# Graph network: four buffers in place of two for the attention rows, and the bias issued first

### What is the reference?

```python
N = 10000; E = 10000; D = 512; H = 8; L = 2
for l in range(L):
    q = ((x @ Wq[l].T + bq[l]) * scaling).reshape(n, H, DH)
    k = (x @ Wk[l].T).reshape(n, H, DH)
    v = (x @ Wv[l].T).reshape(n, H, DH)
    scores = jnp.einsum('ehd,ehd->eh', q[tgt], k[srcidx])
...
    agg = jax.ops.segment_sum(w[:, :, None] * v[srcidx], tgt, num_segments=n)
    attn = agg.reshape(n, D) @ Wo[l].T + bo[l]
    x = _batchnorm(x + attn, g1[l], beta1[l])
    ff = jax.nn.relu(x @ W1[l].T + b1[l]) @ W2[l].T + b2[l]
    x = _batchnorm(x + ff, g2[l], beta2[l])
```

### What was edited?

The tile `attn_rows` gets four buffers in place of two, with a pair of semaphores for each. SyncE issues the bias first, then the loads of four groups, and the load of group g from then on waits for group g-4. TensorE reads buffer g % 4; PSUM keeps its two sets of banks. VectorE and ScalarE do what they did.

```diff
--- before.py
+++ after.py
@@ -1973,13 +1973,13 @@
 
     nc = chip.nc
     bias_col = sb("bo_col", [128, KC])
-    rows = sb("attn_rows", [PARTS, 2, GROUP, D])
+    rows = sb("attn_rows", [PARTS, 4, GROUP, D])
     first, first_mv = sb("first_stats", [128, KC, 6]), sb("first_mv", [128, KC, 2])
     squares = sb("squares", [128, 2, GROUP * PARTS])
     psT = [ps(f"psT_x{b}", KC, [128, GROUP * PARTS]) for b in range(2)]
     agg_t = tiles_of(T.agg[0:N, :])
     done, adone = chip.sem("dve_done"), chip.sem("act_done")
-    rows_in, rows_free = chip.sem2("rows_in"), chip.sem2("rows_free")
+    rows_in, rows_free = ([chip.sem(f"{name}_{n}") for n in range(4)] for name in ("rows_in", "rows_free"))
     psT_ready, psT_free, summed = chip.sem("psT_ready"), chip.sem("psT_free"), chip.sem("summed")
 
     def cols(g):
@@ -1989,30 +1989,30 @@
 
         @block.sync
         def _(sp):
-            for b in range(2):
-                rows_dma(sp, rows[:, b], agg_t[:, b * GROUP:(b + 1) * GROUP], rows_in[b])
             sp.dma_start(bias_col[:], bias).then_inc(chip.sem("bias_in"), 16)
-            for g in range(2, GROUPS):
-                sp.wait_ge(rows_free[g % 2], 1)
-                sp.sem_inc(rows_free[g % 2], -1)
-                rows_dma(sp, rows[:, g % 2], agg_t[:, g * GROUP:(g + 1) * GROUP], rows_in[g % 2])
-            for b in range(2):
-                sp.wait_ge(rows_free[b], 1)
-                sp.sem_inc(rows_free[b], -1)
+            for n in range(4):
+                rows_dma(sp, rows[:, n], agg_t[:, n * GROUP:(n + 1) * GROUP], rows_in[n])
+            for g in range(4, GROUPS):
+                sp.wait_ge(rows_free[g % 4], 1)
+                sp.sem_inc(rows_free[g % 4], -1)
+                rows_dma(sp, rows[:, g % 4], agg_t[:, g * GROUP:(g + 1) * GROUP], rows_in[g % 4])
+            for n in range(4):
+                sp.wait_ge(rows_free[n], 1)
+                sp.sem_inc(rows_free[n], -1)
 
         @block.tensor
         def _(pe):
             for g in range(GROUPS):
                 b = g % 2
-                pe.wait_ge(rows_in[b], ROWS_DMA)
-                pe.sem_inc(rows_in[b], -ROWS_DMA)
+                pe.wait_ge(rows_in[g % 4], ROWS_DMA)
+                pe.sem_inc(rows_in[g % 4], -ROWS_DMA)
                 for c in range(KC):
                     if b < g:
                         pe.wait_ge(psT_free, 1)
                         pe.sem_inc(psT_free, -1)
                     for j in range(GROUP):
                         last = nc.tensor.transpose(psT[b][c][:, j * PARTS:(j + 1) * PARTS],
-                                                   rows[:, b, j, c * 128:(c + 1) * 128], T.ident[0:PARTS, 0:PARTS])
+                                                   rows[:, g % 4, j, c * 128:(c + 1) * 128], T.ident[0:PARTS, 0:PARTS])
                     last.then_inc(psT_ready, 1)
 
         @block.vector
@@ -2025,7 +2025,7 @@
                 dve.wait_ge(psT_ready, 1)
                 dve.sem_inc(psT_ready, -1)
                 if m == KC - 1:
-                    dve.sem_inc(rows_free[g % 2], 1)
+                    dve.sem_inc(rows_free[g % 4], 1)
                 nc.vector.scalar_tensor_tensor(xT[:, m, cols(g)], psT[g % 2][m][:], bias_col[:, m:m + 1], xT[:, m, cols(g)],
                                                ALU.add, ALU.add, accum_out=T.sums[:, m, g:g + 1]).then_inc(done, 1)
```

### What did one profiled run look like?

The page is one execution under the profiler, slowest core; times in us unless marked ns, Lnnn a source line. Parts: engine busy times, 40 slices in busy tenths (PEclk is TensorE's granted clock), DMA queues, the critical chain, the costliest instruction groups (busy, mean ns, idle before and its releaser), DMA issues. The chain is left out here.

```text
span 4321.5 us, 60306 instructions
## 1 busy us (share of the span) xinstructions
PE 3039.8 (70%) x13010; PEld 2358.5 (55%) x13010; DVE 1991.7 (46%) x3652; ACT 1568.8 (36%) x2557; POOL 1854.3 (43%) x1565
## 2 busy tenths in 40 slices
PE   4973322646759989788499567998978849947533
PEld 3961211545547767566388444776756638844322
DVE  2532222645542212355566458442235556636766
ACT  2542220006753333333133332433333313333476
POOL 1236645461110024577388101003457738701498
PEclk9995555557779999899699778999989979968755
DMA  5654442016752222477344530222257724451255
GB/s 174 214 170 78 97 104 35 1 27 193 213 148 81 91 87 91 135 214 216 90 129 130 131 98 13 92 91 86 92 156 217 213 80 130 128 154 53 62 167 155
DMA packets 318035, 522.58 MB, mean 121 GB/s; under 512 B 164437, under 2 KB 176090, under 8 KB 300187
## 3 DMA queue, kind: packets, MB, share of 16 engines
q1 hardware_dynamic: 131888, 355.87, 27.4%
q0 software_dynamic: 186048, 165.69, 16.2%
HBM read 273.35 MB, written 262.22 MB: 124 GB/s over the span
## 5 line engine op out<-in xcount | busy, mean ns | idle before, releaser
L1624 PE MATMUL psP<-w_high,x_high 128*125 128x512 f32 x1920 | 778.3, 405 | 202.5 <-PEq L1620 201.9
L1624 PE MATMUL psP<-w_high,x_low 128*125 128x512 f32 x1920 | 766.4, 399 | 0.0
L1624 PE MATMUL psP<-w_low,x_high 128*125 128x512 f32 x1920 | 764.7, 398 | 0.0
L1576 DVE TENSOR_TENSOR x_low<-xT,x_high 128x1000 fp32r<-128x1000 f32 (+1 forms) x320 | 300.7, 940 | 738.6 <-DVEq L1574 738.6
L1534 ACT ACTIVATE row<-psP 125x512 f32<-125x512 f32 x480 | 287.8, 599 | 811.2 <-ACTq L1533 811.2
L1624 PEld LDWEIGHTS psP<-w_high,x_high 128*125 128x125 f32 x1920 | 360.9, 188 | 347.6 <-issue 262.5
L1568 POOL TENSOR_TENSOR row<-row,bias_row 125x512 f32<-125x512 f32 x160 | 206.5, 1290 | 783.8 <-POOLq L1567 783.8
L1624 PEld LDWEIGHTS psP<-w_high,x_low 128*125 128x125 f32 x1920 | 360.6, 188 | 93.3
L1624 PEld LDWEIGHTS psP<-w_low,x_high 128*125 128x125 f32 x1920 | 361.7, 188 | 85.6
L1524 ACT ACTIVATE x_high<-xT 128x1000 fp32r (+3 forms) x320 | 266.0, 833 | 161.7 <-ACTq L1519 136.4
L1816 POOL DMA_INDIRECT v_rows<-v,src_i x160 | 211.6, 1322 | 172.9 <-issue 158.3
(11 more groups left out here) (297 smaller groups left out, 5808.0 us busy)
## 6 DMA issues: line engine op xcount, KB each, us to landing
k<-row SPq DMA_DIRECT2D x160, 224.0 KB
q<-row SPq DMA_DIRECT2D x160, 224.0 KB
v<-row SPq DMA_DIRECT2D x160, 224.0 KB
attn_rows<-agg SPq DMA_DIRECT2D x40, 896.0 KB
agg_l<-xT SPq DMA_DIRECT2D x40, 448.0 KB
agg<-xT SPq DMA_DIRECT2D x20, 896.0 KB
xin_d<-in_x SPq DMA_DIRECT2D x40, 448.0 KB
x_rows<-xin_d SPq DMA_DIRECT2D x20, 896.0 KB
```

The costliest lines, as they stand in the source:

```text
L1576: nc.vector.tensor_tensor(x_low[:, b], xs, x_high[:, b], ALU.subtract).then_inc(s["split_ready"], 1)
L1624: last = nc.tensor.matmul(psP[k % 4][0:PARTS], x[:, b, c, j * PARTS:(j + 1) * PARTS], w[:, c], start=n == 0, stop=n == len(parts) - 1)
```

### How fast was the old version?

| | |
|---|---|
| time, median of 3 runs | 4306.33 us (4304.45 to 4313.85) |
| the profiled execution: time, span | 4323.27 us, 4321.5 us |
| granted TensorE clock, mean of that execution | 0.829 of full speed |
| busy: TensorE, VectorE, ScalarE, GpSimd | 70%, 46%, 36%, 43% of the span |
| the stage that changes, first layer: first load issued, next stage's first load issued | 2424.0 us, 2546.7 us |
| the same, second layer | 3807.1 us, 3924.7 us |

### What was predicted before the run?

The prediction took late-arriving rows, loaded through two buffers, to bound the stage. Savings of 31 and 26 us, less an estimated 0.4 us a layer for the bias, made -56 us: 4306 to 4250 us, range 4236 to 4272.

### Did it help?

The kernel now needs 0.78% less time.

| | before | with the change |
|---|---|---|
| time, median | 4306.33 us (4304.45 to 4313.85) | 4275.15 us (4266.30 to 4279.64) |
| ratio | | 0.9922, 95% interval 0.9902 to 0.9942 |
| the profiled execution: time, span | 4323.27 us, 4321.5 us | 4276.43 us, 4274.6 us |
| stage, first layer (first issue of SyncE to the first issue of the next stage) | 122.7 us | 100.3 us |
| stage, second layer | 117.6 us | 95.9 us |

The kernel is 31 us faster by the medians (25 to 42 us by the interval of the ratio). The forecast was 56 us, and 4275 us lies above its range.

The account below looks back on a forecast made before the run.

Parts of the forecast that it names:

- what bounded the stage: In the once-per-layer stage, rows arrive too late: two buffers cost a round trip per pair of groups, 5.73 and 5.46 us a group.
- the pace of the delivery: Stage's steady part: an always filled queue at 257 GB/s delivers a group in 4.0 us, taken as 4.1; saves 31 and 26 us.
- The bias: Stage start: first rows wait for the bias issue, estimated 0.4 us a layer; the first addition can run earlier, counted as nothing.
- Later stages keep their lengths: Stages behind this one: no work is removed, lengths stay, give or take a few us from another granted clock.
- the clock didn't take back what was won: Rival, later stages: the busier stage lowers their granted clock by as much as is won, about 4306 us; within 0.2% had 0.04.

### Why was the prediction right in direction and too large in size?

**The direction, and what bounded the stage: right.** The prediction said that with two buffers the stage waits for a round trip, a load being issued only when a group has been consumed, and that more buffers would turn that into the pace of the delivery. The change shortened the stage from 122.7 to 100.3 us in the first layer and from 117.6 to 95.9 us in the second, 44.1 us in all. This is the main cause of the measured outcome: the DMA queue, busy for 71 to 73% of the stage's middle before, is busy for all of it after. That delivery is the new limit was shown from both sides. With three buffers the two stages took 196.3 us, as with four (196.2), and the kernel 4276.2 us. With half the loads left out and all of the engines' work kept, a group took 3.17 us in place of 4.65 and 4.38, and the stages 77.1 and 78.1 us. The granted clock was higher there (0.90, against 0.75 and 0.76), but at 1.2 GHz a group's work is an estimated 4.14 us (3.57 of transposes and 0.57 of idle time between groups), still less than the full queue's pace.

**The term that was mis-sized: the pace of the delivery.** The prediction divided the bytes by the busy share of the queue (15.29 MB in 82 us at 72.5%), got 257 GB/s, and took it for what a queue that is always full delivers: 4.0 us a group, 4.1 with some jitter. A full queue gave 227 and 242 GB/s, and a group took 4.65 and 4.38 us. Over 18 or 19 groups that is 10 and 5 us; the stages came out 8 and 4 us longer than the 92 us a layer that the forecast stood for, which is 12 of the 25 us between 4250 and 4275. The error is in the reading: a queue that comes and goes moves its packets faster than one that runs on. Slices of the trace before reach 316 and 336 GB/s, those of the full queue with four buffers 292 at most. An 8 KB packet (one partition's share of a load) takes 509 and 485 ns before but 566 and 534 ns after. It isn't that fewer are under way: packets that started with at least 15 under way took 482 and 453 ns before, 568 and 535 ns after. Those that started 0.8 to 2.5 us after the queue woke took 394 and 377 ns before, and as little after (391 and 354 ns). But before the change it woke for every two loads or so, and after it once a stage. Two rivals for the slower packets are out. With the rows of a group in one piece of DRAM, not 160 KB apart, the queue gave 236 and 244 GB/s and the kernel took 4275.8 us. With the loads alone, all engines idle, it gave 247 and 233 GB/s. Why a queue that has just woken is faster stays open.

A smaller part of the pace is not bandwidth. A load is 1.024 MB, so 227 and 242 GB/s are 4.51 and 4.23 us a group, where TensorE took 4.65 and 4.38. No run isolates these 0.14 and 0.15 us.

The Trainium skill, "DMA: Bandwidth & Descriptors", section "Bandwidth", has 425 GB/s for 16 MB from HBM into 128 partitions on GpSimd's path. No run here comes near it for 20.5 MB a stage on SyncE's queue into 125 partitions: 227 to 247 GB/s in the eight stretches that were read of a full queue. The path and the shape differ, and the measurement decides. The same page of the Trainium skill, section "Why a DMA increments its semaphore by 16 and not by 1", has a copy spread over up to 16 engines by the divisors of its slowest dimension, by which the 13-partition piece of each load would use 13. The trace agrees: beside the 8 KB packets of 14.4 loads, the first stretch of 65 us with four buffers has 407 packets of 4 bytes, 28 a load, where one from each engine used would be 16 + 13 = 29. Thirteen engines would then move 8 rows a group where the mean is 7.8, an estimated 0.1 us a group, about the size of the 0.14 us above; no run here varied it.

**The bias: nothing was counted, and it has a small gain of its own.** The prediction said that the first addition would run earlier and counted nothing for it, because delivery sets the pace. With two buffers and only the bias moved, the kernel took 0.9984 of the time of before (0.9971 to 0.9997), and the stages 112.4 and 114.0 us where two traces of the kernel before have 117.6 to 122.7. In sum that is some 14 us of stage in one execution, 4 us by the medians. With four buffers it can't be told apart: four buffers with the bias issued last were not tried, but a stage that waits for the delivery has little use for an earlier addition. Why two buffers run at 5.2 us a group with the bias first, and at 5.5 to 5.7 us without, is only partly shown. The first three groups were 2 to 4 us shorter in each layer (16.5 and 16.7 us, against 18.7 to 20.2), which fits a first addition that runs earlier and frees the buffers earlier. In one of the two layers TensorE also had a higher clock (0.80 granted, 0.64 to 0.71 in the traces of before).

**From the trace to the medians.** The other 13 of the 25 us lie here. The profiled executions differ by 46.8 us (4323.27 and 4276.43), and the two stages by 44.1; the medians differ by 31. The prediction subtracted what it read in an execution of 4323 us from a median of 4306. A second trace of the kernel before, in an execution of 4318 us, has the stage just as long (119.8 and 120.0 us), so the gain of the stage is real; the rest of the kernel moves. In the first trace the stage's first load was issued at 2424.0 us, in the second at 2420.4, so 3.6 of the 5 us between these two executions passed ahead of the stage. Two later medians of the kernel before were 4314.4 and 4315.6 us, over executions from 4304.8 to 4325.3, and the three-buffer kernel, at 4276.2, was 38 us below the first of them. About 8 to 9 us of the gap is thus the scatter of the kernel before, between executions or between chips. What makes it scatter was not found.

**Later stages keep their lengths: right within a few us.** The stretch between the two, from the next stage's first issue in the first layer to SyncE's load of the side rows (some 11 us ahead of the second layer's stage), took 1247.3 to 1249.1 us in three traces with two buffers and 1250.5 to 1254.3 us in four with three or four buffers. The granted clock is 0.94 and TensorE's busy time 1069 to 1071 us in all seven, so the clock didn't take back what was won. The 1 to 7 us in between, some 4 in the mean, have no shown cause; with the 8 to 9 us above they are about the 13.

### What carries over to other kernels?

The busy share of a queue that comes and goes doesn't give the rate of a full one. The full queue gave 10 to 12% less than bytes over busy time had promised (227 GB/s against 257 in the first layer, 242 against 269 in the second). Slices of 2 us that are at least 90% busy are no better a source: in the 82 us read before the change there are 21 of them, with 258 GB/s in the mean. The 227 and 242 GB/s came from stretches of 65 us in which the queue never ran empty. Once the queue never runs empty a further buffer is worth nothing: here three did all that four did (196.3 and 196.2 us for both stages), by 1.0 MB a load with 7.4 us from issue to first use in the kernel with two. And a forecast read from one execution should be weighed against the spread of the kernel's own time, which was 20 us here, two thirds of what was measured as the gain.

### What did the runs show of the hardware?

- Loads of 1.0 MB in rows of 8 KB into 125 partitions, on SyncE's queue: 227 to 247 GB/s when three or four are always in flight, with engines busy or idle and rows near or far; up to 347 GB/s in single slices of 1.25 us when the queue wakes for one or two.
- An 8 KB packet took 473 and 490 ns on average in the stages with half the loads, 479 to 509 ns with two buffers and 529 to 566 ns with the queue full. Quick packets are those soon after the queue has woken (354 to 394 ns from 0.8 to 2.5 us after it, 572 and 537 ns more than 8 us after it in the change), not those with few others under way.
- Sixteen float32 transposes of 125x128 took 3.57 us at 1.2 GHz and 1.90 us at 2.4 GHz. With half the loads the stage ran at a granted clock of 0.90 and 0.89 where it has 0.75 and 0.76 in the change and 0.71 and 0.66 before. TensorE idled 0.57 us between groups there, and mostly 4 to 5 us (3.4 to 7.0) ahead of every second group in the kernel before.
